# Layer 2 by batch element: self-attention tail, cross-attention and feed-forward part in a staggered order

### Which function is being tuned?

```
def layer2(x, y):                          # per batch element: x 512x128, y 77x128
    h = ln(x, ln1); q, k, v = h@sa_wq+sa_bq, h@sa_wk+sa_bk, h@sa_wv+sa_bv
    x = x + attention(rope(q)*8**-0.5, rope(k), v, causal=True) @ sa_wo + sa_bo
    h = ln(x, ln2); q = h@ca_wq+ca_bq; k, v = y@ca_wk+ca_bk, y@ca_wv+ca_bv
    x = x + attention(rope(q)*8**-0.5, rope(k), v, causal=False) @ ca_wo + ca_bo
    h = ln(x, ln3)
    return x + gelu(h@fc1_w + fc1_b) @ fc2_w + fc2_b
```

### Which lines change?

Layer 2 is put in the order of the batch elements. While the second element's self-attention groups run, TensorE also turns the first element's rows (after block m = 19), projects them (20), turns the normed rows (24), projects the queries (27) and swaps them for the rotation (28), all in bank 7, which the groups' own turns also use. The first element's cross-attention maxima begin at the end of the self-attention groups; a maxima step covers two bands instead of four, so there are 16 steps instead of 8. The second element's projection, norm and queries lie between the first one's cross-attention maxima and head groups; the first one's projection and norm lie between the second one's head groups; and the first one's feed-forward hidden blocks come before the second one's output projection. VectorE, ScalarE and GpSimd get the matching order. GpSimd works out the first element's norm factors between two causal cuts.

```diff
+FIRST_STATE_AT, FIRST_PROJECTED_AT, FIRST_TURNED_AT, FIRST_QUERIES_AT, FIRST_SWAPPED_AT = 19, 20, 24, 27, 28
+MAX_SLOT = (1, 2, 0, 1, 2, 0, 1, 2) + (2, 0, 0, 1, 2, 0, 1, 2)
+SCORE_SLOT = (2, 0, 1, 2, 0, 1, 1, 2) + (2, 0, 1, 2, 0, 1, 2, 0)
+HIDDEN_2 = (2, 3, 0, 1)
@@ GpSimd, in diagonals()
+                            m = n // 2
+                            if m == FIRST_PROJECTED_AT + 1:
+                                rstds_of("L2.ln2", 0)
+                            if m == FIRST_TURNED_AT + 1:
+                                add_bias("L2.co", "L2.ln2.xh", 0, 1)
@@ TensorE, in self_heads(), before: head_outputs()
+                            if g == V:
+                                pe.wait_ge(S("add.x"), count("L2.ca0", "x") + 1)
...
+                            head_turn("L2.sa", g)
+                    if m == FIRST_STATE_AT:
+                        turn_half(xh, "L2.sa.out", 0, V, bank=7)
+                    if m == FIRST_PROJECTED_AT:
+                        project_half("L2.ca0", W["L2_xattn_sa_wo"], 0, 7)
+                    if m == FIRST_TURNED_AT:
+                        pe.wait_ge(S("heads.out"), count("L2.sa", "out") + V + 1)
+                        turn_half(xh, "L2.ln2.xh", 0, bank=7)
+                    if m == FIRST_QUERIES_AT:
...
+                        second_queries(0)
+                    if m == FIRST_SWAPPED_AT:
+                        second_swapped(0)
+                    if m >= last - 1:
+                        between(m - last + 1)
@@ TensorE, cross_heads()
+                def maxima(i):
+                    at = i // 2 * P
+                    for j in range(2):
+                        band = 2 * (i % 2) + j
+                        r = slice(BAND * band, BAND * (band + 1))
+                        mm = pe.matmul(ps[:, 2 * MAX_SLOT[i] + j, 0:V * M], qT[r, at:at + P], km2[r, i // (2 * QB), :, :],
+                                       start=True, stop=True)
+                    mm.then_inc(S("heads.sc"), 1)
...
+                def rest():
+                    after("max", 2)
+                    maxima(4)
+                    turn_half(xh, "L2.sa.out", 1, V, bank=7)
+                    after("max", 3)
+                    maxima(5)
+                    project_half("L2.ca0", W["L2_xattn_sa_wo"], 1, 7)
...
+                    shifts(0)
+                    scores(0)
+                    after("qs", 2)
+                    scores(1)
+                    turn_half(xh, "L2.ln2.xh", 1, bank=7)
+                    after("qs", V)
+                    scores(2)
+                    second_queries(1)
+                    after("e", 1)
+                    scores(3)
+                    outputs(0)
+                    second_swapped(1)
...
+                    turn_half(xh, "L2.ca.out", 0, V, bank=7)
+                    shifts(1)
+                    scores(8)
+                    after("qs", V + 2)
+                    scores(9)
+                    project_half("L2.co", W["L2_xattn_ca_wo"], 0, 7)
...
+                    turn_half(xh, "L2.ln3.xh", 0, bank=7)
+                    outputs(7)
...
@@ TensorE, staggered_feed_forward()
+                for n in range(2):
+                    hidden_block(n)
+                first_state()
+                for n in range(2, FC):
+                    hidden_block(n)
+                outputs()
+                out_rows(name, w2, 0)
+                state_of_second()
+                pe.wait_ge(S("state.T"), state(name, 1))
+                for n in range(FC, B * FC):
+                    hidden_block(n)
+                out_rows(name, w2, 1)
@@ TensorE, layer 2
-                head_outputs("L2.sa", ...)
-                out_project("L2.ca0", W["L2_xattn_sa_wo"], "L2.sa.out", V)
-                turn_state(xh, "L2.ln2.xh")
...
-                feed_forward("L2.ff", l2_w1, l2_w2)
+                first_maxima, rest, last_turn, second_outputs = cross_heads()
+                self_heads(first_maxima)
+                rest()
+                staggered_feed_forward("L2.ff", l2_w1, l2_w2, last_turn, second_outputs,
+                                       lambda: turn_half(xh, "L2.ln3.xh", 1, bank=7))
```

VectorE's order in the change (ScalarE's follows TensorE's in the same way):

```diff
+            def self_heads():
+                for g in range(B * V - 1):
+                    if g == V:
+                        add_to_x("L2.ca0", 7, [0])
+                    head_copied("L2.sa", g, QB)
+                    if g == V:
+                        moments("L2.ln2", 0, "L2.ca0.x", 1)
+                    head_divided("L2.sa", g)
+                    if g == V:
+                        normal("L2.ln2", 0)
+                    if g == V + 1:
+                        second_queries(0)
...
+                maxima(0)
+                maxima(1)
+                head_copied("L2.sa", B * V - 1, QB)
+                maxima(2)
+                head_divided("L2.sa", B * V - 1)
...
+                add_to_x("L2.ca0", 6, [1])
+                maxima(6)
+                maxima(7)
+                moments("L2.ln2", 1, "L2.ca0.x", 1)
+                shift(0)
+                shift(1)
+                normal("L2.ln2", 1)
...
+                second_queries(1)
+                copied(1)
+                divided(0)
+                maxima(8)
+                maxima(9)
+                copied(2)
+                divided(1)
...
```

More of the change, by code:

```diff
@@ L576, in flat_scaled @@
                                        ).then_inc(S("cross.scaled"), 1)
[L578 to L599, removed]
+            if stop >= 2:
+                diagonals()
+                rstds_of("L2.ln2", 1)
+                add_bias("L2.co", "L2.ln2.xh", 1, B)
+                if stop >= 3:
+                    pool.wait_ge(S("heads.pv"), count("L2.sa", "pv") + 4 * T)
+                    pool.memset(v_band[:, :, :, :, :], 0.0).then_inc(S("L3.v.base"), 1)
+                for h in range(B):
+                    rstds_of("L2.ln3", h)
+                    add_bias("L2.ff", "L2.ln3.xh", h, h + 1)
+            if stop >= 3:
+                for h in range(B):
+                    rstds_of("L3.ln1", h)
+                    add_bias("L3.ca0", "L3.ln1.xh", h, h + 1)
+                shift_pairs()
+                flat_scaled()
+                for h in range(B):
+                    rstds_of("L3.ln3", h)
+                for h in range(B):
+                    add_bias("L3.ff", "L3.ln3.xh", h, B)
         @block.tensor
@@ L678, in out_rows, with staggered_feed_forward, hidden_block @@
                 mm.then_inc(S("add.o"), 1)
+            def staggered_feed_forward(name, w1, w2, first_state, outputs, state_of_second):
+                def hidden_block(n):
+                    k, c = divmod(n, FC)
+                    if n >= 4:
+                        pe.wait_ge(S("ff.hid"), count(name, "hid") + n - 3)
+                    pe.matmul(ps[:, HIDDEN_2[n % 4], :], tile(w1, c), half(xT, k), start=True, stop=True
+                              ).then_inc(S("ff.h"), 1)
+                pe.wait_ge(S("ffw.loaded"), 96)
+                pe.wait_ge(S("state.T"), state(name, 0))
+                pe.wait_ge(S("heads.e"), count("L2.ca", "e") + 2 * B * V)
+                for n in range(2):
[10 more added lines that the diff above has]
+                out_rows(name, w2, 1)
             def feed_forward(name, w1, w2):
@@ L722, in project_half @@
                 mm.then_inc(S(f"{name}.o"), 1)
[L724 to L736, removed]
             def causal_maxima():
@@ L768, in head_shifts, with head_turn, second_queries, second_swapped @@
                         at = ((b * QB + qb) * V + v) * P
-                        mm = pe.transpose(ps[:, g, qb * P:(qb + 1) * P], neg_max[:, at:at + P], ident[:, :])
+                        mm = pe.transpose(ps[:, bank(g), qb * P:(qb + 1) * P], neg_max[:, at:at + P], ident[:, :])
                     mm.then_inc(S("heads.maxT"), 1)
-            def head_outputs(name, blocks, rows, keys, values, ready, each):
+            def head_turn(name, g):
+                pe.wait_ge(S("heads.o"), count(name, "o") + g + 1)
+                for qb in range(QB):
+                    mm = pe.transpose(ps[:, 7, qb * P:(qb + 1) * P], o_sb[:, g % 2, qb * P:(qb + 1) * P], ident[:, :])
+                mm.then_inc(S("heads.ot"), 1)
+            def second_queries(k):
+                pe.wait_ge(S("state.T"), state("L2.ca", k))
+                project("L2.ca", W["L2_xattn_ca_wq"], k, 7).then_inc(S("L2.ca.q.mm"), 1)
+            def second_swapped(k):
+                pe.wait_ge(S("L2.ca.qraw"), k + 1)
+                pe.matmul(ps[:, 7, :], swap[:, :], half(qT, k), start=True, stop=True).then_inc(S("L2.ca.swapped"), 1)
+            def self_heads(between):
                 def scores(m):
-                    g, kb = divmod(m, blocks)
+                    g, kb = divmod(m, QB)
                     b, v = divmod(g, V)
@@ L812, in head_outputs @@
-                last = B * V * blocks
+                last = B * V * QB
                 for m in range(last + PV_BEHIND):
```

(244 more changed lines are left out.)

158 lines of the change are left out of this document (53 added, 105 removed).

### What does the profiler show before the change?

One profiled execution on the slowest core, in us unless ns is written; L12 is line 12 of the kernel. 1 busy time (PEld: TensorE's weight loads), 2 busy tenths in 40 slices (PEclk: granted clock), 3 DMA queues, 4 the chain that ended last, 5 costly groups with the idle time before them and its releaser, 6 DMA issues.

```text
span 576.6 us, 7976 instructions
## 1 busy us (share of the span) xinstructions
PE 410.9 (71%) x2721; PEld 215.6 (37%) x2721; DVE 367.9 (64%) x808; ACT 247.1 (43%) x481; POOL 238.3 (41%) x378
## 2 busy tenths in 40 slices
PE   6769665966888999966897597266666656344497
PEld 3535544633333433333522455022223222222346
DVE  2543656254999511145833516999998898989742
ACT  2003332313100466632073151789997786334341
POOL 4024033255300244434000122599997799236420
PEclk9758965978899999997598689555555555655699
DMA  9300000000000000000000000278886668122401
GB/s 273 117 1 1 3 1 1 1 0 0 1 2 1 1 1 2 1 1 1 0 1 0 2 0 2 41 141 148 147 154 119 115 123 149 37 47 51 86 1 36
DMA packets 88974, 26.08 MB, mean 45 GB/s; under 512 B 81061, under 2 KB 88167, under 8 KB 88935
## 3 DMA queue, kind: packets, MB, share of 16 engines
q1 hardware_dynamic: 88935, 25.58, 22.5%
HBM read 5.61 MB, written 0.52 MB: 11 GB/s over the span
## 4 chain that ended last, share of the span: by engine, by line
PE 40%; DVE 32%; POOL 19%; issue 5%; ACT 2%; DMA 2%; POOLq 0%; DVEq 0%; ACTq 0%
POOL k_stack L554 12%; DVE k_stack L1616 8%; PE ps L785 6%; PE ps L799 5%; POOL stats L545 3%; PE ps L677 3%; PE ps L618 3%; PE ps L689 3%; DVE stats L1710 2%; DVE xh L1291 2%; POOL rstd L467 2%; PE ps L808 2%; PE ps L610 2%; DVE cr_max L1401 2%; DVE cr_sum L1415 2%
## 5 line engine op out<-in xcount | busy, mean ns | idle before, releaser
L1710 DVE TENSOR_REDUCE stats<-ps 128x2 f32<-128x1024 f32 x64 | 77.7, 1214 | 2.4 <-PE ps L1045 2.0
L1148 ACT ACTIVATE e_buf<-ps 128x1024 f32<-128x1024 f32 (+4 forms) x56 | 39.6, 778 | 86.2 <-PE ps L785 86.2
L1247 ACT ACTIVATE e_buf<-ps,stats,sders 128x512 f32<-128x512 f32 x88 | 67.7, 774 | 18.3 <-POOL stats L545 18.3
L1065 PE MATMUL ps<-k_stack,q_stack 128*32 128x128 bf16 x512 | 38.6, 307 | 40.7 <-DVE k_stack L1723 40.6
L554 POOL TENSOR_SCALAR k_stack<-e_buf,stats 128x512 int16<-128x512 f32 x88 | 62.7, 723 | 2.1 <-DVE stats L1717 1.5
L465 POOL TENSOR_SCALAR rstd<-mv 128x4 f32<-128x4 f32 x18 | 4.1, 228 | 140.2 <-DVE mv L1285 137.2
L1065 PEld LDWEIGHTS ps<-k_stack,q_stack 128*32 128x32 bf16 x512 | 22.3, 129 | 70.3 <-DVE k_stack L1723 68.3
L1616 DVE TENSOR_REDUCE k_stack<-ps 128x4 f32<-128x1024 f32 (+3 forms) x32 | 45.0, 1483 | 2.6 <-PE ps L758 2.6
L1045 PE MATMUL ps<-q_stack 32*128 32x512 bf16 x128 | 37.6, 588 | 12.4 <-ACT e_buf L1247 8.9
L413 POOL TENSOR_SCALAR_AFFINE_SELECT e_buf<-e_buf 128x256 f32<-128x256 f32 x44 | 17.6, 407 | 66.1 <-ACT e_buf L1148 65.3
L610 PE MATMUL ps<-ident,xh 128*128 128x128 f32 x80 | 18.9, 383 | 33.6 <-DVE xh L1291 32.6
(11 more groups left out here) (269 smaller groups left out, 881.5 us busy)
## 6 DMA issues: line engine op xcount, KB each, us to landing
wsq<-in_squares SPq DMA_DIRECT2D x3, 384.0 KB, 4.7
k_stack<-k_stack SPq DMA_TRANSPOSE x64, 3.1
spread<-in_spread SPq DMA_DIRECT2D x1, 896.0 KB, 6.7
x<-in_x SPq DMA_DIRECT2D x1, 512.0 KB, 4.2
l_w<-in_L_xattn_W_ff SPq DMA_DIRECT2D x2, 256.0 KB, 7.1
l_w<-in_L_xattn_fc_w SPq DMA_DIRECT2D x2, 256.0 KB, 7.7
l_w<-in_L_xattn_ff_w SPq DMA_DIRECT2D x1, 512.0 KB, 8.7
out<-x SPq DMA_DIRECT2D x2, 256.0 KB, 2.3
```

The costliest lines, as they stand in the source:

```text
L1065: mm = pe.matmul(ps[BAND * band:BAND * (band + 1), 7, qb * P:(qb + 1) * P], v_band[:, kb, b, V * band + v, :], t_keys[n % len(t_keys)][:, ...
L1148: act.activation(e_ring[n % len(e_ring)][0:rows, :, 0:N - kb * P], ps[0:rows, 2 * (n % 3):2 * (n % 3) + 2, 0:N - kb * P], ACT.Exp).then_in ...
L1247: act.activation(e_ring[n % len(e_ring)][:, j, :], ps[:, 2 * (n % 3) + j, :], ACT.Exp, bias=stats[:, 1, c:c + 1], scale=sders[:, 8:9], acc ...
L1710: dve.tensor_reduce(stats[:, 0, c:c + 2], ps[:, 2 * (n % 3):2 * (n % 3) + 2, :], AX, ALU.max, negate=True).then_inc(S("ints.nm"), 1)
```

### How long did it take before?

| what | before |
|---|---|
| median of 3 runs | 579.68 us |
| the profiled execution's own time | 578.32 us |
| its span, first to last instruction | 576.6 us |
| TensorE (PE) busy / weight loads (PEld) | 410.9 us (71%) / 215.6 us |
| VectorE (DVE) busy | 367.9 us (64%) |
| ScalarE (ACT) / GpSimd (POOL) busy | 247.1 us / 238.3 us |
| mean granted TensorE clock | 0.748 |

### What was predicted before the run?

No engine fills 249 to 352 us; the chain through one stage of both elements at a time bounds it. Terms: 7.3 - 5.3 - 16 - 8 = -22 us, with 1 us of gain taken off for smaller maxima: 559 us, 549 to 570.

### What happened to the run time?

Change in run time: -4.0%.

The changed kernel takes 555.28 us, the median of 4 runs (554.78 to 559.42), against 579.71 us before (4 runs in the same comparison): ratio 0.9597, 95% interval 0.9568 to 0.9627. The profiled execution took 555.38 us with a span of 553.7 us.

A forecast was written before the change was run, and what follows sets the result against it.

The forecast's parts named there:

- the new order would still let the clock fall: Behind the self-attention groups: stalls of the new order lower TensorE's clock, so only 8 of 16 us saving is counted.
- Cost of the moved path in the self-attention part: Under the second element's self-attention groups: first element's path adds about 5.3 us of work plus 2 us of estimated stalls.
- Idle time taken out behind it: Between 249 and 352 us: two thirds of TensorE's 24 us of idle time goes, 16 us.
- Clock: Between 249 and 352 us: TensorE's 79.00 us become about 63 at full clock; half that saving counted, 8 us.
- The smaller maxima: Cross-attention maxima in 16 smaller steps: they take 1 us off the forecast gain.
- The way to the other side: Whole 103 us stretch: TensorE stops often enough to stay at clock 0.50; kernel about 602 us; chance of slower 0.04.

### Why was the prediction right?

The forecast was 559 us, 20.7 us less than before; measured were 555.28 us, 24.4 us less. The mechanism held: waits taken off TensorE, and a clock that falls less. One reason failed, that the new order would still let the clock fall, and by TensorE's busy time the clock was the term furthest off.

**The main cause.** Behind the self-attention groups of layer 2 the old order made TensorE wait for the layer norm and the query rotation of both elements. Those waits cost twice: TensorE stood still for 25.3 of 107.7 us, and after stops of 4.6 and 3.3 us its granted clock fell to 0.50 (1.2 GHz), 0.81 on average. The change lays the first element's norm, projections and queries under the second one's self-attention groups, where TensorE is busy all the time, and its last norm under the cross-attention groups. The longest stop is then 1.6 us, the clock stays at 1.00, and this part takes 76.4 us. Each share was measured on its own: the old order with idle matmuls (their results are read by nobody) in TensorE's waits, which held the clock at 1.00 and left the order as it was, took 571.0 us, 9.6 us less in this part; from there to the changed kernel, both at 1.00, layer 2's stretch shrinks by another 16.1 us, which the order brings.

**Where the gain sits.** With the first element's path put back behind all self-attention groups the kernel took 573.7 us; with idle matmuls in its stops, 566.7 us. With the last norms and the feed-forward part put back, 563.4 us. With both put back, 580.5 us, the time of the kernel before. So hiding the first element's path to the cross-attention is about three quarters of the gain (20.4 us in the trace, of which 8.0 us are the clock), and that tail, the last norms and the feed-forward part, is the rest (6.6 us). How the tail splits between waits and clock stays open: in the run with idle matmuls there (562.1 us) the total did not move clear of its scatter.

**The terms of the forecast.**

- Cost of the moved path in the self-attention part: 5.3 us of work and 2 us of stalls forecast. The part grew by 5.7 us, of which the moved matmuls took 4.4 us on the chain. TensorE's idle time in it rose by 0.5 us only, and four of the sixteen maxima steps (16 of 64 matmuls) already run there, so the 5.7 us are not all the moved path. Both sizes were forecast too high; the matmul durations came from a stretch at a mean clock of 0.80, and at 1.00 they are shorter.
- Idle time taken out behind it: 16 us forecast, 13.9 us measured (25.3 to 11.4 us, in a part that ends at layer 3's first row maxima; the forecast's stretch ended at 352 us).
- Clock: 8 us forecast. The prediction held that TensorE's work would take 16 us less at full clock and counted only half, "since stalls of the new order will still let the clock fall". They did not: the clock was 1.00 in the whole part. Measured are 9.6 us in the old order with idle matmuls, and 12.3 us by TensorE's busy time between the old and the new order. The 16 us were about right: with the clock held at 1.00 in the old order, the kernel's own groups of matmuls sum to 70.7 us in place of 85.5, some 15 us less. The half was too low.
- The smaller maxima (16 steps over two bands in place of 8 over four): 1 us forecast. VectorE was busy 1.0 us longer with them; what that added to the kernel's time was not tried alone. The rows, of the kernel before and the changed one:

```profile
L1631 DVE TENSOR_REDUCE k_stack<-ps 128x16 f32<-128x1232 f32 x8 | 11.2, 1440 | 1.7 <-PE ps L735 1.7
L1641 DVE TENSOR_REDUCE k_stack<-ps 128x8 f32<-128x616 f32 x16 | 12.2, 794 | 2.2 <-PE ps L881 1.8
```

That the sum came within 3.7 us is in part luck: by TensorE's busy and idle time the clock gave 4.3 us more than forecast and the moved path cost 1.6 us less, while 2.1 us less idle time went.

**The way to the other side** was that the new order stops TensorE often enough to leave it at 0.50. It did not occur, but part of it was seen: with the first element's path put back behind the self-attention groups, TensorE ran at 0.50 from about 262 to 288 us.

The Trainium skill, "TensorE: Matmul & The Clock Gate", section "HAM oscillation — how this bites in real kernels", says that long waits for DMA between bursts of matmuls throw the array back to half clock, and that a loop order which closes the waits keeps it at full clock. This case's traces agree, for waits on VectorE and GpSimd: 0.81 with the long waits, 1.00 without them.

### What carries over to other kernels?

A wait on a chain of small vector operations can cost more than its length if TensorE has nothing else to do: read the granted clock in the windows behind it, and price the work that then runs at half speed. Matmuls that nobody reads, put into the waits of the old order, price the clock without rewriting the schedule; here that took 9.6 of 25.7 us ahead of any reordering. And look first for a stretch that keeps the engine busy, with independent work on either side: laying one batch element's path under the other's matmuls made that part 5.7 us longer, and saved 20.4 us net of that.

### What did the runs show of the hardware?

- How long the clock stays at half after a stop differs widely. In the kernel before, a stop of 4.6 us was followed by 3 us at 0.53 (261 to 264 us) and then 1.00; the next one, of 3.3 us, by 0.50 until about 288 us. With the first element's path put back behind the self-attention groups, a stop of 4.7 us was followed by some 25 us at 0.50, among them 6 us, from 274 to 280 us, in which TensorE was busy all the time. That time holds two more stops (2.2 and 1.6 us); which of them kept the clock down was not tried.
- The same short stop did and did not lower the clock. Ahead of the second element's shifts TensorE waited 1.8 us both with the last norms and the feed-forward part put back and with idle matmuls added behind that, in code that the two share: in the first profile the clock stayed at 1.00, in the second it fell to 0.75 and 0.68. The window of the first around this stop:

```profile
288.00:291.00 3.00, 1.18 (x14) 0.91 (x9) 2.21 (x6) 0.00 (x0) 0.00 (x0) 1.00 0.00 0
```

- The variants with idle matmuls in the new order scatter more than the kernel before in the same comparison (558.96 to 565.72 us against 579.1 to 580.2 us). With the first element's path put back and idle matmuls in its stops, the two faster runs (564.85 and 565.32 us) have a mean clock of 0.782 and the two slower ones (568.12 and 568.25 us) 0.768. That fits the clock as the reason; it was not tried.
- A row-maxima step of half the size took 794 ns against 1,440 ns: two half steps took about 150 ns more than one full step (2 x 794 - 1,440).
